# Reordering the first feed-forward of an eight-layer kernel: gates ahead of ups, x rounded in place, the next layer's norm inside the down projection

## The diff under test

Gates of all four groups are projected first, then the ups, through six PSUM banks in turn. x is rounded in place (no shared tile). The partition maximum of x goes over a TensorE transpose, a VectorE reduction and a TensorE product with a row of ones; the other four stay on GpSimd. Layer 3's constants on VectorE move behind the rounding of x. The gates of groups 0 and 1 are rounded ahead of the ups' maxima, and ScalarE's and VectorE's later steps interleave. The rounded products stay in place, and each group's down projection has a bank of its own. Ahead of it stand 30 products into a bank nobody reads. Layer 1's first norm statistics, shift and rotation are in the feed-forward's VectorE program, between the updates, and GpSimd's key-times-value products no longer wait for all updates. GpSimd's bias rows and the key rotation of groups 0 and 1 move into layer 0's attention, group 2 stands behind the maxima, group 3 in layer 1. (In the diff, context that only repeats the kernel before is cut.)

```diff
         def l0f_pool(pool, ended):
-            for k in range(5):
-                if k == 1:
-                    l1a_ahead_pool(pool, ended)
-                pool.wait_ge(l0f_max, k + 1)
+            for k in range(1, 5):
+                pool.wait_ge(l0f_max, k + 2)
                 pool.partition_all_reduce(...)
-            l1f_const_pool(pool, ended)
+            l1a_ahead_pool(pool, ended)
...
         def l0f_scale_dve(dve, ended, k, unit=None):
+            total = f_scale[:, k, 1:2]
             if k == 0:
-                l3a_weights_dve(dve, ended)
-            dve.wait_ge(l0f_allmax, k + 1)
+                dve.wait_ge(l0f_spread, 1)
+                dve.tensor_reduce(f_row[:, :], bank[4][0:1, 0:128], AX_X, ALU.max).then_inc(l0f_max, 1)
+                dve.wait_ge(l0f_spread, 2)
+                total = bank[4][:, 128:129]
+            else:
+                dve.wait_ge(l0f_allmax, k)
...
         def l0f_act(act, ended):
+            turned_act(act, L0F, 0, group4(f_xnT, 0))
+            turned_act(act, L0F, 1, group4(f_xnT, 1))
+            for i in range(NG):
+                projected(0, i)
+                if i + 2 < NG:
+                    turned_act(act, L0F, i + 2, group4(f_xnT, i + 2))
+            for i in range(NG):
+                projected(1, i)
+            for i in range(NG - 1):
+                sigmoids(i)
+            rounded_up(0)
+            sigmoids(NG - 1)
+            for i in range(1, NG):
+                rounded_up(i)
...
         def l0f_dve(dve, ended):
+            l0f_max_dve(dve, 0)
+            l0f_scale_dve(dve, ended, 0)
+            for i in range(NG):
+                x = group(f_xn, i)
+                l0f_round_dve(dve, ended, 0, x, x, x).then_inc(l0f_xq, 1)
+            l3a_weights_dve(dve, ended)
+            for i in range(NG):
+                maxima(1, i, f_gate)
+            l0f_max_dve(dve, 1)
+            l0f_scale_dve(dve, ended, 1)
+            rounded_gate(0)
+            rounded_gate(1)
+            for i in range(NG):
+                maxima(2, i, f_up)
+            l0f_max_dve(dve, 2)
+            rounded_gate(2)
+            gated(0)
+            l0f_scale_dve(dve, ended, 2)
+            rounded_gate(3)
+            for i in range(1, NG):
+                gated(i)
+            l0f_max_dve(dve, 3)
+            l0f_scale_dve(dve, ended, 3)
...
-            with dve.Fori(0, NG // 2) as pair:
-                for k, q in enumerate((f_q, f_q2)):
-                    i = pair * 2 + k
-                    dve.wait_ge(l0f_t4, i + 1)
-                    dve.tensor_scalar(q.rearrange("p c t -> p (c t)"), f_gate[:, bass.ds(i * GW, GW)], ROUND,
-                                      f_scale[:, 4, 2:3], ALU.subtract, ALU.mult).then_inc(l0f_oq, 1)
-                for k in range(2):
-                    update_dve(dve, L0F, pair * 2 + k, 1 + k)
+            for i in range(NG):
+                g = l0f_group(f_gate, i)
+                dve.wait_ge(l0f_t4, i + 1)
+                dve.tensor_scalar(g, g, ROUND, f_scale[:, 4, 2:3], ALU.subtract, ALU.mult).then_inc(l0f_oq, 1)
+            update_dve(dve, L0F, 0, 1)
+            norm_stats_dve(dve, ended, L1A, 0)
+            update_dve(dve, L0F, 1, 2)
+            l1a_shift_dve(dve, 0)
+            for i in range(2, NG):
+                update_dve(dve, L0F, i, 1 + i)
+            l1a_rotated_dve(dve, ended, 0)
...
         def l0f_pe(pe):
+            pe.wait_ge(l0f_max, 1)
+            pe.transpose(bank[4][0:1, 0:128], f_scale[:, 0, 0:1], W("ident")).then_inc(l0f_spread, 1)
+            pe.wait_ge(l0f_max, 2)
+            pe.matmul(bank[4][:, 128:129], f_one[:, :], f_row[:, :], start=True, stop=True).then_inc(l0f_spread, 1)
...
+            turn(0)
+            turn(1)
+            for i in range(NG):
+                projected(0, i)
+                if i + 2 < NG:
+                    turn(i + 2)
+            for i in range(NG):
+                projected(1, i)
+            pe.wait_ge(l0f_t3, NG)
+            for _ in range(WARM):
+                pe.matmul(bank[5][:, :], identb[:, :], onesb[:, :].unsqueeze(1).to_broadcast([128, 4, 128]), start=True, stop=True)
+            for i in range(NG):
+                pe.wait_ge(l0f_oq, i + 1)
+                q = l0f_group(f_gate, i).rearrange("p (c t) -> p c t", c=C0)
+                for b in range(GB):
+                    for c in range(C0):
+                        last = pe.matmul(by4(1 + i)[:, b, :], q[:, c, b * 128:b * 128 + 128], f_wT[:, 6 + c, :],
+                                         start=(c == 0), stop=(c == C0 - 1))
+                last.then_inc(y_ready, 1)
...
         def l0a_pool(pool, ended):
             for i in range(NG):
                 if i + 2 < NG:
                     norm_pool(pool, L0A, i + 2)
+                    pool.wait_ge(ln_rstd, normed(L0A) + i + 3)
+                if i == 0:
+                    weights(pool, 2)
+                    bias_high(pool, ended, W("l1_expertb"), e_bias[:, :], e_left[:, :])
+                if i == 1:
+                    ended(bias_low(pool, ended, e_bias[:, :], e_left[:, :], e_mid[:, :]))
                 l0f_norm_pool(pool, i)
+                pool.wait_ge(l0f_rstd, i + 1)
+                if i == 1:
+                    bias_pieces(pool, ended, W("l3_b2"), g_b2[:, :], b_left[:, :], b_mid[:, :]).then_inc(l3f_bias, 1)
+                    pool.wait_ge(l3f_bias, 1)
+                    l1a_keys_pool(pool, ended, 0)
+                if i == 2:
+                    l1a_keys_pool(pool, ended, 1)
...
         def l1a_pool(pool, ended):
-            pool.wait_ge(x_updated, X0 + 4 * L1A)
             for i in range(NG):
                 norm_pool(pool, L1A, i)
...
+                if i == 0:
+                    pool.wait_ge(l1a_kv, NK)
+                    l1a_keys_pool(pool, ended, 3)
```

More of the change, by code:

```diff
@@ L144, in build @@
         onesb = sb("onesb", [128, 128], BF16)
+        f_one = sb("f_one", [1, 128])
         onehot = sb("onehot", [96, GB * H4, 128], BF16)
@@ L322, in update_dve, with bias_high @@
             dve.wait_ge(x_updated, X0 + 4 * l + i + 1)
-        def bias_pieces(eng, ended, row, rows, left, mid):
+        def bias_high(eng, ended, row, rows, left):
             ended(eng.memset(rows, 0.0))
@@ L328, in bias_pieces, with bias_low @@
             ended(eng.tensor_tensor(left, row, rows[0:1, :], ALU.subtract))
+        def bias_low(eng, ended, rows, left, mid):
             ended(eng.tensor_copy(rows[32:33, :], left))
@@ L332, in bias_pieces @@
             return eng.tensor_copy(rows[64:65, :], left)
+        def bias_pieces(eng, ended, row, rows, left, mid):
+            bias_high(eng, ended, row, rows, left)
+            return bias_low(eng, ended, rows, left, mid)
         def bias_pe(pe, k, rows):
@@ L577, in build, with l0f_max_dve, l0f_scale_dve @@
         GW = C0 * T
+        WARM = 30
         areas[0] = B * D
[L579 to L584, removed]
+        f_xnT = work(B * D)
+        f_s = work(GW)
+        f_up, f_gate = work(NG * GW), work(NG * GW)
         f_wT = work(9, 128)
+        f_sig = work(NG * GW)
+        f_unit = sb("f_unit", [128, 1])[:, :]
+        assert areas[0] <= AREA
+        f_row = sb("f_row", [1, 1])
         l0f_var, l0f_rstd, l0f_w, l0f_wT_psum, l0f_wT, l0f_max, l0f_allmax, l0f_xq, l0f_psum, l0f_copied, \
-            l0f_gq, l0f_sig, l0f_u, l0f_scaled, l0f_t2, l0f_t3, l0f_t4, l0f_oq = (
+            l0f_gq, l0f_sig, l0f_u, l0f_scaled, l0f_t2, l0f_t3, l0f_t4, l0f_oq, l0f_spread = (
                 sem(f"l0f_{n}") for n in "var rstd w wT_psum wT max allmax xq psum copied gq sig u "
-                "scaled t2 t3 t4 oq".split())
-        def l0f_scale_dve(dve, ended, k, n, unit=None):
-            dve.tensor_reduce(f_scale[:, k, 0:1], f_amax[:, k, 0:n], AX_X, ALU.max).then_inc(l0f_max, 1)
-            if k == 0:
-                l3a_weights_dve(dve, ended)
-            dve.wait_ge(l0f_allmax, k + 1)
+                "scaled t2 t3 t4 oq spread".split())
+        def l0f_max_dve(dve, k):
+            dve.tensor_reduce(f_scale[:, k, 0:1], f_amax[:, k, :], AX_X, ALU.max).then_inc(l0f_max, 1)
+        def l0f_scale_dve(dve, ended, k, unit=None):
+            total = f_scale[:, k, 1:2]
+            if k == 0:
+                dve.wait_ge(l0f_spread, 1)
[4 more added lines that the diff above has]
+                dve.wait_ge(l0f_allmax, k)
             if unit is not None:
                 ended(dve.tensor_tensor(f_scale[:, k, 1:2], f_scale[:, k, 1:2], unit, ALU.mult))
-            ended(dve.tensor_scalar(f_scale[:, k, 2:3], f_scale[:, k, 1:2], 1.0 / QMAX16, 1e-12, ALU.mult, ALU.max))
+            ended(dve.tensor_scalar(f_scale[:, k, 2:3], total, 1.0 / QMAX16, 1e-12, ALU.mult, ALU.max))
             last = dve.reciprocal(f_scale[:, k, 3:4], f_scale[:, k, 2:3])
@@ L636, in l0f_act, with projected, sigmoids @@
                 act.activation(f_wT[:, 3 * k:3 * k + 3, :], by4(1 + k)[:, 0:3, :], ACT.Copy).then_inc(l0f_wT, 1)
[L637 to L642, removed]
```

(110 more changed lines are left out.)

## The computation

```python
def act_qdq(x):                      # one scale over the whole tensor
    scale = jnp.maximum(jnp.max(jnp.abs(x)) / 32767.0, 1e-12)
    return jnp.clip(jnp.round(x / scale), -32768.0, 32767.0) * scale
...
x = act_qdq(x)                       # x is the layer norm of the stream
up = act_qdq(x @ lpbq_dequant(w_up).T)
gate = act_qdq(x @ lpbq_dequant(w_gate).T)
sig = fixed_qdq_u16(jax.nn.sigmoid(gate))
gate = act_qdq(gate * sig)
o = act_qdq(gate * up)
return o @ lpbq_dequant(w_down).T    # added to the stream, times tanh(g)
```

## Baseline

| what | value |
|---|---|
| median of three runs | 775.47 us |
| the profiled execution's time | 776.88 us |
| its span in the trace | 775.0 us |
| TensorE busy | 609.2 us, 79% |
| VectorE busy | 518.5 us, 67% |
| ScalarE busy | 373.8 us, 48% |
| GpSimd busy | 163.9 us, 21% |
| mean granted TensorE clock | 0.865 |
| TensorE busy, 101 to 133 us | 0.00 us |
| VectorE busy, 101 to 133 us | 29.01 us |

### Its profile

One profiled execution on the slowest core, in us unless ns is written; L12 is line 12 of the kernel. 1 busy time (PEld: TensorE's weight loads), 2 busy tenths in 40 slices (PEclk: granted clock), 3 DMA queues, 4 the chain that ended last, 5 costly groups with the idle time before them and its releaser, 6 DMA issues.

```text
span 775.0 us, 10912 instructions
## 1 busy us (share of the span) xinstructions
PE 609.2 (79%) x3821; PEld 415.4 (54%) x3821; DVE 518.5 (67%) x1211; ACT 373.8 (48%) x883; POOL 163.9 (21%) x172
## 2 busy tenths in 40 slices
PE   4645810178997999989896768998988999999886
PEld 2543300175774666657785335655575555556554
DVE  4694788737996676655666467566664887879443
ACT  4422669433014465564322144555565776777421
POOL 3110800158860015000000021322251010100010
PEclk9875965588999999986555679999999999999999
DMA  8500000000000000000000000000000000000000
GB/s 308 242 0 0 1 0 0 0 0 1 1 0 1 1 1 1 0 1 1 1 0 1 0 1 1 1 1 1 1 1 1 1 2 2 1 1 2 1 27 27
DMA packets 3506, 12.34 MB, mean 16 GB/s; under 512 B 512, under 2 KB 640, under 8 KB 3328
## 3 DMA queue, kind: packets, MB, share of 16 engines
q1 hardware_dynamic: 3456, 11.69, 4.0%
HBM read 10.64 MB, written 1.05 MB: 15 GB/s over the span
## 4 chain that ended last, share of the span: by engine, by line
PE 41%; issue 28%; DVE 22%; ACT 4%; POOL 3%; DMA 1%; SPq 1%; DVEq 0%; POOLq 0%; ACTq 0%
PE bank L1946 4%; PE bank L934 4%; PE bank L927 3%; PE bank L1993 2%; PE bank L2037 2%; PE bank L754 2%; PE bank L2008 2%; PE bank L2026 2%; PE bank L742 2%; PE bank L2328 2%; PE bank L1651 2%; PE bank L1948 2%; PE bank L2337 1%; POOL rstd L294 1%; PE bank L308 1%
## 5 line engine op out<-in xcount | busy, mean ns | idle before, releaser
L294 POOL TENSOR_TENSOR rstd<-var,minus_half 128x4 f32<-128x4 f32 x28 | 28.8, 1027 | 354.0 <-DVE var L247 354.0
L2186 ACT ACTIVATE area<-bank,area 128x128 f32<-128x128 f32 x256 | 74.3, 402 | 7.3 <-DVE area L2236 7.3
L754 PE MATMUL bank<-area 128*128 128x128 f32 x96 | 15.7, 343 | 56.3 <-DVE area L719 56.3
L2236 DVE TENSOR_REDUCE area<-bank 128x4 f32<-128x512 f32 x64 | 41.1, 683 | 22.2 <-PE bank L2328 22.2
L1767 ACT ACTIVATE area<-bank,area 128x128 f32<-128x128 f32 x128 | 36.3, 376 | 29.0 <-DVE area L1859 29.0
L1931 POOL TENSOR_TENSOR area<-area 128x512 f32<-128x512 f32 x32 | 32.6, 1041 | 68.8 <-DVE area L1850 68.8
L754 PEld LDWEIGHTS bank<-area 128*128 128x128 f32 x96 | 15.4, 257 | 57.4 <-DVE area L719 57.4
L1825 DVE COPY area<-bank 128x512 f32<-128x512 f32 x24 | 16.5, 689 | 37.9 <-PE bank L1946 29.9
L2337 PE MATMUL bank<-pack,area 128*128 128x128 f32 x256 | 36.4, 278 | 6.0 <-ACT area L2194 5.1
L1946 PE MATMUL bank<-xnT,pack 128*128 128x512 f32 x64 | 38.1, 701 | 3.8 <-DVE area L1825 2.6
L2241 DVE TENSOR_REDUCE area<-area 128x4 f32<-128x512 f32 x64 | 40.8, 677 | 0.4
(11 more groups left out here) (341 smaller groups left out, 1518.6 us busy)
## 6 DMA issues: line engine op xcount, KB each, us to landing
pack<-in_pack SPq DMA_DIRECT2D x1, 4309.5 KB, 21.1
out<-x_all SPq DMA_DIRECT2D x4, 256.0 KB, 2.4
pack<-in_pack SPq DMA_DIRECT2D x1, 576.0 KB, 11.0
x_all<-in_x SPq DMA_DIRECT2D x2, 256.0 KB, 4.9
area<-in_cell SPq DMA_DIRECT2D x2, 256.0 KB, 5.3
area<-in_seq SPq DMA_DIRECT2D x2, 256.0 KB, 5.5
ctxT<-in_ctxT SPq DMA_DIRECT2D x2, 256.0 KB, 5.4
ctx<-in_ctx SPq DMA_DIRECT2D x2, 256.0 KB, 6.4
```

Of the source, the lines that this page charges most:

```text
L294: pool.tensor_tensor(rstd[:, :], var[:, :], minus_half[:, :], ALU.pow).then_inc(ln_rstd, 1)
L754: last = pe.matmul(by4(1 + k)[:, b, :], q[:, c, b * 128:b * 128 + 128], f_wT[:, 6 + c, :], start=(c == 0), stop=(c == C0 - 1))
L2186: last = act.activation(c_p[:, m % 4, g, :], by4(4 + m % 4)[:, g, :], ACT.Exp, bias=c_nmax[:, m % 4, g:g + 1])
L2236: dve.tensor_reduce(c_nmax[:, m % 4, :], by4(4 + m % 4), AX_X, ALU.max, negate=True).then_inc(l3a_max, 1)
```

## Expected

The prediction took a serial chain, mostly on VectorE, to set the first feed-forward's end while TensorE waits. It summed 775.5 - 9 (start and middle) - 12 (tail) + 3 (first attention) to about 757 us, range 749 to 766.

## Timing with the edit

Run time went down by 1.1%.

The kernel after takes 763.82 us (median of four runs, 761.16 to 767.06), the kernel before 775.25 us (four runs, 771.04 to 777.14). The ratio of the runs is 0.989, with a 95% interval of 0.9851 to 0.9928. The change makes the kernel faster, by the medians 11.4 us of the 18.5 us that were forecast. The ratio, here and in the experiments, is the one recorded for the runs, not the quotient of the medians shown (0.985 here); by the ratio the gain is 8.5 us. The profiled execution took 764.0 us; its span is 762.2 us, 12.8 us shorter than before.

What follows compares the result with a forecast made beforehand.

Steps and rivals of the forecast that it cites:

- The first attention: Layer 0's attention: GpSimd's moved key rotations and bias pieces slow operations and delay a norm, costing about 3 us.
- way to a slower kernel: First attention: GpSimd's moved work nearly doubles VectorE's 26 us between 30 and 60 us; time 780 us, chance of slower 0.04.
- The rival that fell: First attention, from the experiments: norms wait in GpSimd's queue behind the big load; without it about 757 us; no chance given.
- The start: First feed-forward's beginning: first maximum over TensorE and x not waiting for layer 3's constants save about 2.5 us.
- GpSimd's gap ahead of its first maximum: First feed-forward: GpSimd's first-call gap may come back at the second maximum, leaving 6 us saved instead of 9.
- The middle: First feed-forward: gate rounding starts near 88 us instead of 105; 9 us saved, the feed-forward's beginning included.
- The tail: Last rounding to layer 1's products: shorter down projection over layer 1's norm and rotation, 25 us instead of 37; 12 saved.

## Afterwards

### Why the prediction was right in direction and too large

**The first attention (forecast: 3 us lost; measured: 8.95).** This is the step that failed: that GpSimd's key rotations and bias pieces, moved into the first attention where VectorE is nearly always busy, would cost "about 3". The mechanism was named, the size was off by a factor of three. The gain itself came where it was expected, 8.8 us in the feed-forward and 11.4 behind it, as the two traces read. The main cause of the measured outcome, that 11 us remain of it instead of 18, is one part of the change: the bias rows of layer 1's experts, operations of 1 to 2.1 us each on GpSimd, all but one of them (a fill) on a single partition with 1024 elements. VectorE's operations of 0.17 to 0.34 us that start beside them last about as long as they do: one addition 1.97 us instead of 0.17, four normalisations 5.52 instead of 1.11. All moved bias rows together delayed the attention by 6.2 us and the key rotations by 1.8, by taking out either, both or none. Of the rest, 0.4 us was there before any moved work ran, and 0.4 lay in a stretch of TensorE's work where the granted clock was 0.50 instead of 0.64. With the experts' rows alone taken to layer 1 in pieces, the feed-forward's last norm started at 66.14 us instead of 72.33 and the kernel took 759.54 us, ratio 0.9807 against 0.989 (the intervals just overlap). The prediction gives no working for its 3 us, and its way to a slower kernel speaks of a factor, "nearly doubles". What the trace shows is no factor: a short operation pays for the whole of the long one that it meets, and the four on the chain met four long ones in a row, one for one (1.14 to 2.28 us each instead of 0.34, beside operations of 1.03 to 2.11 us).

The Trainium skill, page "SBUF — State Buffer", section "SBUF: two separate sides", says that VectorE and GpSimd share one pair of ports as an exclusive lock, which whichever starts first holds for its whole instruction, and that on VectorE's side this concerns instructions in a two-port mode, and those with two SBUF inputs where GpSimd's reads SBUF too. By that rule the trace agrees for two operations: the 1.97 us addition has two SBUF inputs and ends with GpSimd's subtraction, and a reduction with one input takes 1.35 us both in the kernel before, with GpSimd silent, and after the change beside GpSimd's key rotations. The normalisations read one tensor; that they run in a two-port mode is not shown by any run here.

**The rival that fell.** The trace after also allows the reading that the norms are late because GpSimd's queue waits for the big weight load, which lands at 32.5 us. With the rows formed from a weight that lands earlier, the norms were not held up, and still the feed-forward's last norm came at 74.19 us and the kernel took 768.28 us. In the kernel after, the queue held the one norm on the chain for half a microsecond.

**The start (forecast: 2.5 us; measured: 2.6).** The forecast had two reasons, the first maximum going over TensorE and x no longer waiting for layer 3's constants on VectorE. Only the first counted: before the change the constants ended at 69.1 us, and VectorE then waited 1.39 us for GpSimd's maximum. The first maximum over TensorE took the chain from the last norm to the rounding of x in 4.9 us instead of 7.5 (77.21 - 72.33 against 70.85 - 63.38). GpSimd's gap ahead of its first maximum did not delay the second, as the prediction had feared: GpSimd was idle for 23.67 us ahead of it, and VectorE had the result 0.64 us after asking.

**The middle (forecast: 9 us with the start; measured: 8.8).** Gate rounding was to start near 88 us instead of 105, and starts at 97.8; less the 8.95 us of the attention, that is 88.9. From there to the maximum of gate times sigmoid the forecast added 26.2 us as before the change, 7 for the ups' maxima and 1. That held to the microsecond: 97.8 + 26.2 + 7 + 1 is 132.0, and this maximum stands at 131.65. The gain is real and was spent by the first attention.

**The tail (forecast: 12 us; measured: 11.4).** The down projection takes 12.55 us in one piece (forecast 12.3), and TensorE then goes on without a wait through the context products and the six sums to layer 1's products at 175.83, 25.7 us behind the last rounding (forecast 25, without a working). Layer 1's first norm ran under the projection, as forecast; its rotation ran behind it (166.31 to 171.81 us, the projection ending at 165.40), hidden beside the context products and the sums. Whether the 30 idle products ahead of the projection are what keeps it short was not tried apart; TensorE's granted clock in the 18.5 us ahead of the last rounding was 0.68, with TensorE busy 8.52 us of them on those products, where it was 0.50, the lower level of 1.2 GHz, with TensorE idle.

**The way to a slower kernel**, that GpSimd's moved work would nearly double VectorE's 26 us of the first attention and the time end at 780, was right in kind: GpSimd's work beside VectorE. The loss, 8.95 us, is about a third of those 26.

### What to carry to other kernels

Work moved to an idle engine is not free when that engine and a busy one block each other: price each short operation on the chain that will start beside the moved ones at the length of the moved operation that it meets, not by a factor. Look at what the moved operations stand beside, since the experts' rows cost 6 us beside the first attention's norms and about 2.5 in the gaps of layer 1. And before work goes between two calls of another kind on GpSimd, look in the trace for the idle time that each change of kind costs.

### What the runs showed of the hardware

GpSimd stood still for 6.7 to 7.6 us between a cross-partition reduction and the next two-input operation, in every kernel here (6.82 us in the one before), and for 5.7 to 5.9 us on the way to a reduction wherever that wait could be seen (5.66 us in the one before; after the change it lies within idle time). A fill and a cast ran directly behind the reduction (0.99 and 1.63 us), and the gap came with the first two-input operation. With ordinary work put between the second and the third of the five maxima, the pair of gaps took 13 us of GpSimd's time. VectorE waited for a part of it: 6.66 us for the third maximum with the bias rows there, 2.97 with the key rotations and 14.94 with both, where the kernel after has no wait. The kernel took 769.11, 768.22 and 776.91 us, and the kernel before 772.01 on the same chip; with both it was slower than before the change. Rows of 1.0 to 2.1 us between two long products in layer 1 showed no such gap.

The Trainium skill, page "GPSIMD Engine Reference", section "Instruction dispatch", gives about 6 us for the first call to a freshly loaded GpSimd kernel, a routine of that engine. The gaps of 5.7 to 5.9 us are of that size, though no run here shows that a load fills them; that they return at each change, and that the way back is longer (6.7 to 7.6 us), these runs add.
